# Stacked attention in a four-layer decoder: eight rows per dimension, one copy for both tiles, maxima and zeros in a slot of their own

## The chip, the core and the metric

The kernel runs on one NeuronCore of a Trainium2 chip. The metric is device time in microseconds of one execution. Beside the times stands one profiled execution, whose trace is quoted below.

## What is computed

A decoder of four layers works on `x` of 8 sequences of 128 tokens with 128 features, and on a context of the same shape. Each layer is self attention (of four kinds), cross attention with 16 heads of 8 dimensions, and a feed-forward net (of four kinds), each with a layer norm ahead and a residual behind. Five of the eight attentions go through the function that is changed: the cross attentions of all four layers, and the self attention of layer 3, which has a fixed sparse mask. For one head they compute

```
q, k, v = xn @ Wq + bq, ctx @ Wk + bk, ctx @ Wv + bv
p = softmax(q @ k.T * scale + bias_or_mask)
x = x + concat_heads(p @ v) @ Wo + bo
```

## The kernel before

All data stays in on-chip memory after the loads at the start. The stages run one behind the other, each in a block of its own with one program per engine, and engines wait for each other by semaphores.

**Stacks.** `stacked_attention` (L458) computes scores in bf16 on TensorE at nearly float32 accuracy. Queries and keys are split into three bf16 parts (high, middle, low), and the products of parts that matter are summed in one contraction: for each of the 8 dimensions of a head, six rows lie below each other in a *query stack* and a *key stack*, row i with query part `QUERY_PARTS[i]` and key part `KEY_PARTS[i]` (L44 to L46). One head takes 48 rows. Heads are worked in pairs, one in partitions 0 to 63 (tile t = 0) and one in 64 to 127 (t = 1). `scores(b, h)` (L598, matmuls in L632) makes the scores of batch b for half h of the eight pairs, contracting over the 48 rows.

**Maxima.** DVE takes the maximum of each score row (`largest`, L942), POOL splits it into three parts (`split`, L864 to L870), TensorE transposes them (`turn_peaks`, L644), and ACT copies the result to `peaksT` (`take_peaks`, L772). `turned(b, h)` (L647, matmuls in L665) computes the scores again in turned form and subtracts the maxima in the same contraction: from batch 2 on, SP copies the three parts of the maxima into three rows below the 48 of each tile (L566), against which the key stack holds rows of minus one, so that 51 rows are contracted. In batches 0 and 1 separate matmuls (L673) subtract them. ACT takes the exponential (L784), TensorE weighs the values (L692).

**How the stacks are filled.** Part m of a half h of the batches goes from `query_parts` into every row that holds it. One DMA copies one part, for one row number, for one tile: 64 partitions, 64 KB (L539). There are 6 x 2 such copies per half, 24 per stage. SP issues those of tile 0 and ACT those of tile 1, each behind the step that makes its part: the high part of half 0 by ACT (L499), the others by DVE (L891 to L900, the low part by L900). In the cross stages the key stack is filled ahead, during an earlier stage (`stack_ahead`, L455, 12 copies of 128 KB; `ones_ahead`, L448, two copies of minus ones). In L3's self stage the keys are copied beside the queries in the same way (L526), which makes 24 copies on each queue.

**Order of work around the start of a stage.** TensorE ends the query products (L721), then runs filler matmuls that keep it busy (`keep_busy`, L328: 32 of them in a cross stage, 20 in L3's self stage, where bf16 identity is multiplied by itself), and then `scores(0, 0)`, which waits for the copies of half 0. ACT issues its copies, then loads the table for the exponential (L814) and waits for the first maxima (L772). In L0's cross stage it computes three small things (L809 to L813) in between.

Of the kernel before, what the change touches and what calls it, by code (L numbers as in the profile page):

```python
# [42 lines left out]

QUERY_PARTS = (0, 0, 1, 0, 2, 1)  # L44
KEY_PARTS = (0, 1, 0, 2, 0, 1)
TERMS, PARTS = 6, 3  # L46
ROUND = 12582912.0
# [50 lines left out]
def build(nc, packs, x_dram, ctx_dram, out_dram):  # L98
    with ExitStack() as ctx:
        def sb(name, shape, dt=F32):  # L100
            return ctx.enter_context(nc.sbuf_tensor(name, shape, dt))
# [6 lines left out]
        for p, parts in COLUMNS.items():  # L108
            at = 0
# [37 lines left out]
        peaksT = sb("peaksT", [128, 2, T], BF16)  # L147
# [18 lines left out]
        P, A, V, G = Steps(), Steps(), Steps(), Steps()  # L166
# [183 lines left out]
        def half(ap, h):  # L350
            return ap[:, HB * h:HB * h + HB]
# [27 lines left out]
        TILE = 64  # L379
        stack_rows = TERMS * HD  # L380
        query_stack, own_stack = (flat_all(scratch[:, 4 * j:4 * j + 4]).bitcast(BF16).rearrange(
# [16 lines left out]

        ahead_copies = [(m, term, t) for m in range(PARTS) for term in range(TERMS) if KEY_PARTS[term] == m for t in range(2)]
        ahead = {  # L400
# [14 lines left out]
        def as_rows(part):  # L415
            return part.rearrange("p (b t) -> p b t", b=B)
# [19 lines left out]
        def values_ahead(pool, pack, wait):  # L436
# [5 lines left out]
            last.then_inc(pool_done, G.step("ahead_values"))  # L442

        def ones_ahead(queue, pack):
            stack = ahead[pack]["stack"]
            for t in range(2):
                first = TILE * t + stack_rows
                queue.dma_start(stack[first:first + PARTS].rearrange("m q (c b) t -> m (q c) (b t)", b=2),  # L448
                                minus_ones[:]).then_inc(keys_ahead, 16)

        def stack_ahead(queue, pack, copies):

            for m, term, t in copies:
                queue.wait_ge(parts_ahead, ahead_count(pack, m))
                queue.dma_start(ahead[pack]["stack"][TILE * t + term:TILE * t + stack_rows:TERMS],  # L455
                                as_rows(ahead[pack]["parts"][m])[TILE * t:TILE * t + TILE]).then_inc(keys_ahead, 16)

        def stacked_attention(pack, q, k, scale, q_b=None, k_b=None, wv=None, vb=None, ob=None, values=values,  # L458
                              self_attention=False, mask=None, keep=None, bias=None, prepare=False):

            made = [] if wv is None else ["v0", "v1"]
# [13 lines left out]
            def placed(b):  # L475

                return 32 * (len(range(direct + (direct + b) % 2, B, 2)) * n + (b - direct) // 2 + 1)

# [32 lines left out]

            def tile_of(stack, t, p, b, rows=stack_rows):
                return stack[TILE * t:TILE * t + rows, p, b]

            def stack_keys_of(queue, m, h, t):

                if m == 0:
                    queue.wait_ge(act_done, A.after("khigh"))
                elif m == 1:
                    queue.wait_ge(vec_done, V.after("kmid"))  # L520
                else:
                    queue.wait_ge(pool_done, G.after("klow"))
                for term in range(TERMS):
                    if KEY_PARTS[term] == m:
                        rows = slice(TILE * t + term, TILE * t + stack_rows, TERMS)
                        queue.dma_start(key_stack[rows, :, HB * h:HB * h + HB],  # L526
                                        half(key_parts[TILE * t:TILE * t + TILE, m], h)).then_inc(
                            keys_stacked_second if h else keys_stacked, 16)

            def stack_queries_of(queue, m, h, t):  # L530
# [5 lines left out]
                for term in range(TERMS):  # L536
                    if QUERY_PARTS[term] == m:
                        rows = slice(TILE * t + term, TILE * t + stack_rows, TERMS)
# [4 lines left out]
            def stack_copies(queue, t):  # L543

                for h in range(2):
                    for m in range(PARTS):
                        stack_queries_of(queue, m, h, t)
                        if not early:
                            stack_keys_of(queue, m, h, t)

            with nc.Block() as block:
                @block.sync
                def _(sync):
                    if not early:
                        for t in range(2):
                            first = TILE * t + stack_rows
                            sync.dma_start(key_stack[first:first + PARTS].rearrange("m q (c b) t -> m (q c) (b t)", b=2),
                                           minus_ones[:]).then_inc(keys_stacked, 16)
                    stack_copies(sync, 0)
                    if not early:  # L560
                        ones_ahead(sync, "L3")
                    for b in range(direct, B):
                        sync.wait_ge(peaks_copied, done + b + 1)
                        for t in range(2):
                            first = TILE * t + stack_rows
                            sync.dma_start(query_stack[first:first + PARTS, :, b],  # L566
                                           peaksT[TILE * t:TILE * t + PARTS * HH, b % 2]).then_inc(
                                peaks_placed[b % 2], 16)
                        if not early:
                            at = 12 * (b - direct) // (B - direct)  # L570
                            stack_ahead(sync, "L3", ahead_copies[at:12 * (b + 1 - direct) // (B - direct)])

                @block.tensor
                def _(pe):
# [23 lines left out]
                    def scores(b, h):  # L598

                        if b == 0 and h == 0:  # L600
                            if early:
                                pe.wait_ge(keys_ahead, 16 * (2 * TERMS + 2) * (ahead[pack]["n"] + 1))
                            else:
                                pe.wait_ge(keys_stacked, 16 * (2 * TERMS + 2))
                        if b == HB and h == 0 and not early:
                            pe.wait_ge(keys_stacked_second, 16 * 2 * TERMS)
                        if b == 0 and h == 0:
# [39 lines left out]
                    def turned(b, h):  # L647
# [14 lines left out]
                        rows = stack_rows if b < direct else stack_rows + PARTS  # L662
                        for i in range(HB):
                            for t in range(2):
                                last = pe.matmul(by_batch(4 + t)[:, i],  # L665
                                                 tile_of(key_stack, t, HB * h + i, b, rows),
                                                 tile_of(query_stack, t, HB * h + i, b, rows),
                                                 start=b >= direct or i == 0, stop=b >= direct)
# [95 lines left out]
                def _(act):  # L764
# [32 lines left out]
                    if early:  # L797
                        act.wait_ge(keys_ahead, 16 * (2 * TERMS + 2) * (ahead[pack]["n"] + 1))
# [305 lines left out]
        def latent_stage(scale, causal):  # L1104
# [33 lines left out]
            with nc.Block() as block:  # L1138
# [66 lines left out]
                def _(vec):  # L1205
                    vec.memset(ln_eps[:], LN_EPS)
                    vec.memset(ones[:], 1.0)
                    vec.memset(minus_ones[:], -1.0)
                    vec.memset(peak_parts[:], 0.0)
                    vec.memset(half_pi[:], float(np.pi / 2))  # L1210
# [1373 lines left out]
```

## Time and profile before

| | |
|---|---|
| time, median of 3 runs | 808.57 us (807.09 to 810.55) |
| the profiled execution's own time | 812.91 us |
| its span, first to last instruction | 811.0 us |
| mean granted clock of TensorE in it | 0.786 |
| busy, share of the span | TensorE 72%, DVE 66%, ACT 41%, POOL 25% |
| DMA, mean over the span | 36 GB/s, 20483 packets |

In rows of the trace, times are microseconds from the start of the span, PE is TensorE's matmul side and PEld its weight loads, SPq and ACTq are instructions that issue DMAs. An instruction's row ends in square brackets with the idle time of its engine before it and what ended that.

### The profile page before, as it was taken

What the parts mean: (1) busy time and instruction counts of PE and PEld (TensorE: products, weight loads), DVE (VectorE), ACT (ScalarE), POOL (GpSimd) and SP (SyncE); (2) the same over time, 40 slices, a digit from 0 to 9 for tenths busy, and PEclk for the clock granted to TensorE, in tenths of its full rate; (3) what the DMA queues carried; (4) which work ended last, traced back from release to release, by engine and by line L of the source; (5) the groups of instructions that cost most, each with busy time, mean ns of one, the idle gap of its engine ahead of it and who ended that gap; (6) DMA issues with size and microseconds to landing.
All of it is one profiled execution on the core that took longest, in us unless ns stands there. A gap on an engine that the chain in (4) does not pass through costs nothing. (4 is left out here: it accounts for less than half of the span.)

```text
span 811.0 us, 14146 instructions
## 1 busy us (share of the span) xinstructions
PE 587.6 (72%) x5569; PEld 321.8 (40%) x5578; DVE 532.5 (66%) x1035; ACT 331.7 (41%) x540; POOL 199.2 (25%) x280
## 2 busy tenths in 40 slices
PE   5899979875482379756644588579996777788664
PEld 2265545543331335423333335343334434444423
DVE  4889958784778467688100057667666688679577
ACT  3136652474575124445233214643331145214435
POOL 1885631210115312012000002002662432111020
PEclk9899989688795596765555585979999998889685
DMA  9400111100001120000200020000000411020000
GB/s 361 210 1 0 41 44 48 34 4 1 0 0 51 31 79 5 3 1 26 58 2 2 2 61 22 3 1 1 1 0 6 153 44 49 11 70 4 2 1 26
DMA packets 20483, 29.57 MB, mean 36 GB/s; under 512 B 3330, under 2 KB 16706, under 8 KB 19778
## 3 DMA queue, kind: packets, MB, share of 16 engines
q1 hardware_dynamic: 15234, 23.96, 8.7%
q10 hardware_dynamic: 5184, 4.72, 1.9%
q8 instruction: 44, 0.72, 0.4%
q14 instruction: 21, 0.17, 0.1%
HBM read 11.56 MB, written 0.52 MB: 15 GB/s over the span
## 5 line engine op out<-in xcount | busy, mean ns | idle before, releaser
L942 DVE TENSOR_REDUCE stack_max<-psum 128x8 f32<-128x1024 f32 x80 | 94.9, 1215 | 37.5 <-PE psum L632 36.3
L784 ACT ACTIVATE probsT<-psum 128x1024 f32<-128x1024 f32 x64 | 65.7, 1026 | 42.2 <-PE psum L665 22.6
L328 PE MATMUL psum<-ident 128*128 128x512 bf16 x308 | 74.2, 399 | 5.7 <-PEq L2104 1.9
L864 POOL CAST peak_parts<-stack_max 128x16 bf16<-128x16 f32 x40 | 8.8, 221 | 238.4 <-DVE stack_max L942 238.4
L2142 PE MATMUL psum<-scratch,weights_L 128*32 128x8 f32 x1016 | 37.7, 212 | 37.0 <-ACT scratch L2184 37.0
L2345 PE MATMUL psum<-normedT_padded,weights_L 128*128 128x512 f32 x128 | 61.0, 619 | 0.1
L2110 DVE TENSOR_TENSOR residual<-residual,psum 128x1024 f32<-128x1024 f32 x1 | 1.2, 1221 | 78.0 <-PE psum L2155 78.0
L328 PEld LDWEIGHTS psum<-ident 128*128 128x128 bf16 x308 | 31.3, 103 | 46.6 <-issue 16.6
L665 PE MATMUL psum<-scratch 51*128 51x128 bf16 (+1 forms) x640 | 39.3, 256 | 14.4 <-ACT probsT L784 11.0
L347 POOL TENSOR_TENSOR residual<-residual,weights_L 128x1024 f32<-128x1024 f32 x7 | 15.9, 2272 | 126.3 <-DVE normed L312 87.7
L2142 PEld LDWEIGHTS psum<-scratch,weights_L 128*32 128x32 f32 x1016 | 25.7, 141 | 53.3 <-ACT scratch L2184 50.3
L2184 ACT ACTIVATE scratch<-psum 128x8 f32<-128x8 f32 x128 | 22.8, 178 | 58.9 <-PE psum L2142 56.1
L2325 POOL TENSOR_TENSOR scratch<-scratch 128x512 f32<-128x512 f32 x28 | 35.5, 1273 | 40.7 <-DVE scratch L2293 40.7
L632 PE MATMUL psum<-scratch 48*128 48x128 bf16 x640 | 37.4, 252 | 7.6 <-DVE stack_max L942 5.5
L1172 POOL TENSOR_TENSOR scratch<-scratch,weights_C 128x512 f32<-128x512 f32 x32 | 36.9, 1179 | 18.7 <-PE psum L1325 18.7
L692 PE MATMUL psum<-probsT,mean_values 128*18 128x128 f32 x768 | 38.4, 330 | 1.9 <-ACT probsT L784 1.6
L2394 ACT ACTIVATE scratch<-psum,weights_L 128x512 f32<-128x512 f32 x32 | 22.0, 687 | 41.2 <-PE psum L2345 41.2
L665 PEld LDWEIGHTS psum<-scratch 51*128 51x128 bf16 (+1 forms) x640 | 23.0, 109 | 31.1 <-issue 14.4
L2283 DVE SCALAR_TENSOR_TENSOR scratch<-psum,weights_L,scratch 128x512 f32<-128x512 f32 x32 | 23.8, 750 | 17.1 <-ACT scratch L2394 17.0
L632 PEld LDWEIGHTS psum<-scratch 48*128 48x128 bf16 x640 | 23.5, 110 | 28.4 <-issue 21.4
L2345 PEld LDWEIGHTS psum<-normedT_padded,weights_L 128*128 128x128 f32 x128 | 23.6, 195 | 27.3 <-issue 24.1
L1325 PE MATMUL psum<-scratch 128*128 128x512 f32 x64 | 33.7, 656 | 1.0 <-POOL scratch L1172 1.0
(369 smaller groups left out, 1265.2 us busy)
## 6 DMA issues: line engine op xcount, KB each, us to landing
scratch<-scratch SPq DMA_DIRECT2D x72, 64.0 KB
scratch<-scratch ACTq DMA_DIRECT2D x72, 64.0 KB
scratch<-scratch SPq DMA_DIRECT2D x28, 128.0 KB
weights_L<-in_L SPq DMA_DIRECT2D x1, 3160.0 KB, 19.5
weights_L<-in_L SPq DMA_DIRECT2D x1, 2561.0 KB, 25.1
weights_L<-in_L SPq DMA_DIRECT2D x1, 1958.0 KB, 13.6
weights_L<-in_L SPq DMA_DIRECT2D x1, 1476.0 KB, 6.9
scratch<-ternary_L SPq DMA_DIRECT2D x10, 128.0 KB
```

The costliest lines, as they stand in the source:

```text
L328: pe.matmul(by_batch(n), ident16[:], over_batches(ident16[:], HB), start=True, stop=True)
L632: last = pe.matmul(by_batch(2 * h + t)[:, i], tile_of(query_stack, t, HB * h + i, b), tile_of(key_stack, t, HB * h + i, b), start=alone, s ...
L665: last = pe.matmul(by_batch(4 + t)[:, i], tile_of(key_stack, t, HB * h + i, b, rows), tile_of(query_stack, t, HB * h + i, b, rows), start= ...
L692: last = pe.matmul(psum[LAT * i:LAT * i + 2 * (HD + 1), sums_bank(b), h * T:(h + 1) * T], values[:, b, 2 * i + h if grouped else HB * h + ...
L784: act.activation(flat(probsT[:, heads]), banks(4, 2) if bias is None else flat(biased_scores[:, heads]), ACT.Exp, scale=scale if bias is N ...
L942: vec.tensor_reduce(out, psum[:, 2 * h:2 * h + 2, :].rearrange("p t (i k) -> p t i k", k=T), AXIS_X, ALU.max).then_inc(half_max, 1)
L1172: last = pool.tensor_tensor(k_heads[:, 4 * g:4 * g + 4], k_rot[:, g, b:b + 1].broadcast_to([128, 4, T]), W("C", "latent_mask").unsqueeze(2 ...
L1325: last = pe.matmul(bank(quad), q_mapped[:, quad, b], k_heads[:, 4 * quad:4 * quad + 4], start=True, stop=True)
L2142: last = pe.matmul(banks(2, 2)[32 * j:32 * j + 32, t * B:(t + 1) * B], W("L2", "wh", 32 * j, 32), states[:, t - 1], start=False, stop=True ...
L2283: stt(out=gated[u % 3], in0=by_batch(2 * (u % 3)), scalar=W("L2", "experts_b", 4 * e + c, 1), in1=sig[u % 3], op0=ALU.add, op1=ALU.mult).t ...
L2325: pool.tensor_tensor(total_at, total_at, part[u % 3], ALU.add).then_inc(pool_done, G.step(f"a{u}"))
L2345: last = pe.matmul(bank(2 * (u % 3) + j), W("L2", "experts", at, 128), half(normedT, h), start=True, stop=True)
```

## The change

Each dimension now has eight rows in a stack, slots 0 to 7, so that the rows of both tiles lie at one step of 8 through all 128 partitions and a head takes 64 rows. Seven slots hold products of parts (the seventh is middle times low, which was left out so far). Slot 6 holds the maxima against minus ones; it is zero until they come. One DMA copies one part for one slot for both tiles: 128 partitions, 128 KB. A half needs seven. SP issues slots 0, 1, 5 and 4 of the queries, ACT slots 3, 2 and 7; of the keys in L3's self stage SP issues 0, 2, 3 and ACT 4, 1, 5, 7. A copy made ahead also serves both tiles, and so does that of the minus ones. The maxima of a batch come by one DMA of all of `peaksT`, whose other rows are zero. At each stage's start SP waits for the layer norm's moments (`aggr`) and copies zeros into slot 6 of the query stack; the first half waits for that copy, too. Scores and turned scores contract all 64 rows of a tile.

```
-QUERY_PARTS = (0, 0, 1, 0, 2, 1)
-KEY_PARTS = (0, 1, 0, 2, 0, 1)
-TERMS, PARTS = 6, 3
+QUERY_PARTS = {0: 0, 1: 0, 2: 1, 3: 0, 4: 2, 5: 1, 7: 1}
+KEY_PARTS = {0: 0, 1: 1, 2: 0, 3: 2, 4: 0, 5: 1, 7: 2}
+SLOTS, PEAK_SLOT, TERMS, PARTS = 8, 6, 7, 3
...
-        minus_ones = sb("minus_ones", [PARTS * 32, 2 * T], BF16)
+        minus_ones = sb("minus_ones", [128, T], BF16)
+        zeros = sb("zeros", [128, T], BF16)
...
+        def constant_rows(queue, stack, constant):
+            return queue.dma_start(stack[PEAK_SLOT::SLOTS].rearrange("r q b t -> r (q b t)"),
+                                   constant[:].unsqueeze(1).broadcast_to([128, B, T]))
+
         def ones_ahead(queue, pack):
-            stack = ahead[pack]["stack"]
-            for t in range(2):
-                first = TILE * t + stack_rows
-                queue.dma_start(stack[first:first + PARTS].rearrange("m q (c b) t -> m (q c) (b t)", b=2),
-                                minus_ones[:]).then_inc(keys_ahead, 16)
+            constant_rows(queue, ahead[pack]["stack"], minus_ones).then_inc(keys_ahead, 16)

         def stack_ahead(queue, pack, copies):
-            for m, term, t in copies:
+            for m, slot in copies:
                 queue.wait_ge(parts_ahead, ahead_count(pack, m))
-                queue.dma_start(ahead[pack]["stack"][TILE * t + term:TILE * t + stack_rows:TERMS],
-                                as_rows(ahead[pack]["parts"][m])[TILE * t:TILE * t + TILE]).then_inc(keys_ahead, 16)
+                queue.dma_start(ahead[pack]["stack"][slot::SLOTS], as_rows(ahead[pack]["parts"][m])).then_inc(
+                    keys_ahead, 16)
...
-                for term in range(TERMS):
-                    if QUERY_PARTS[term] == m:
-                        rows = slice(TILE * t + term, TILE * t + stack_rows, TERMS)
-                        queue.dma_start(query_stack[rows, :, HB * h:HB * h + HB],
-                                        half(query_parts[TILE * t:TILE * t + TILE, m], h)).then_inc(
-                            queries_stacked[h], 16)
+                for slot in slots:
+                    if QUERY_PARTS[slot] == m:
+                        queue.dma_start(query_stack[slot::SLOTS, :, HB * h:HB * h + HB],
+                                        half(query_parts[:, m], h)).then_inc(queries_stacked[h], 16)
...
                 def _(sync):
+                    sync.wait_ge(vec_done, V.after("aggr"))
+                    constant_rows(sync, query_stack, zeros).then_inc(queries_stacked[0], 16)
                     if not early:
-                        for t in range(2):
-                            first = TILE * t + stack_rows
-                            sync.dma_start(key_stack[first:first + PARTS].rearrange("m q (c b) t -> m (q c) (b t)", b=2),
-                                           minus_ones[:]).then_inc(keys_stacked, 16)
-                    stack_copies(sync, 0)
+                        constant_rows(sync, key_stack, minus_ones).then_inc(keys_stacked, 16)
+                    stack_copies(sync, (0, 1, 5, 4), (0, 2, 3))
...
-                        for t in range(2):
-                            first = TILE * t + stack_rows
-                            sync.dma_start(query_stack[first:first + PARTS, :, b],
-                                           peaksT[TILE * t:TILE * t + PARTS * HH, b % 2]).then_inc(
-                                peaks_placed[b % 2], 16)
+                        sync.dma_start(query_stack[PEAK_SLOT::SLOTS, :, b], peaksT[:, b % 2]).then_inc(
+                            peaks_placed[b % 2], 16)
...
-                            pe.wait_ge(queries_stacked[b // HB], 16 * 2 * TERMS * (n + 1))
+                            pe.wait_ge(queries_stacked[b // HB], 16 * (TERMS + (b == 0)) * (n + 1))
...
-                    stack_copies(act, 1)
+                    stack_copies(act, (3, 2, 7), (4, 1, 5, 7))
```

What moves is the list of DMAs on the two queues. On SP, in L0's cross stage and at the end of the stage before it, stood (scratch holds the stacks and the parts, ternary_L parts made ahead; a row shows the destination's shape and how often the row repeats):

```order
L455 DMA scratch<-ternary_L 8x8x1024 x10
L455 DMA scratch<-scratch 8x8x1024 x2
L448 DMA scratch<-minus_ones 3x32x256 x2
L1138 UNCONDITIONAL_BRANCH
L552 UNCONDITIONAL_BRANCH
L539 DMA scratch<-scratch 8x8x512 x12
L566 DMA scratch<-peaksT 3x8x128 x12
```

and now stands:

```order
L457 DMA scratch<-ternary_L 16x8x1024 x5
L457 DMA scratch<-scratch 16x8x1024 x2
L447 DMA scratch<-minus_ones 16x64x128
L1133 UNCONDITIONAL_BRANCH
L552 UNCONDITIONAL_BRANCH
L447 DMA scratch<-zeros 16x64x128
L540 DMA scratch<-scratch 16x8x512 x8
L563 DMA scratch<-peaksT 16x8x128 x6
```

Twelve copies of 8 rows have become eight of 16 rows, twelve of the maxima six, and a copy of zeros stands in front.

On ACT, in the same stage, from the root of the layer norm to the first maxima, stood:

```order
L322 ACTIVATE rstd<-moments,ln_eps 128x8
L342 COPY normedT_padded<-psum 128x4x128 x2
L499 ACTIVATE scratch<-psum,weights_L 128x512
L539 DMA scratch<-scratch 8x8x512 x12
L809 ACTIVATE scratch<-psum,weights_L 128x1024
L811 ACTIVATE small<-weights_L 128x1
L813 ACTIVATE small<-small 128x1
L814 ACT_TABLE_LOAD
L772 CAST peaksT<-psum 128x128
```

and now stands:

```order
L323 ACTIVATE rstd<-moments,ln_eps 128x8
L343 COPY normedT_padded<-psum 128x4x128 x2
L503 ACTIVATE scratch<-psum,weights_L 128x512
L540 DMA scratch<-scratch 16x8x512 x6
L804 ACTIVATE scratch<-psum,weights_L 128x1024
L806 ACTIVATE small<-weights_L 128x1
L808 ACTIVATE small<-small 128x1
L809 ACT_TABLE_LOAD
L767 CAST peaksT<-psum 128x128
```

Twelve issues have become six; nothing else has moved on ACT.

## Rows read from the trace of the kernel before

**Rows 1.** Waits of the whole span (us, times, longest); who waited for L539.

```profile
PE psum L632 <- DMA scratch<-scratch: 2.1, 3, 1.1
...
  PE psum L628: 0.6, 1
```

**Rows 2.** Timeline at the start of L0's cross stage: start, duration, instructions, idle before.

```profile
127.81 0.64 DVE L305 BATCH_NORM_AGGREGATE moments<-stats 128x2 f32<-128x6 f32 x8
...
134.03 7.07 PE L328 MATMUL psum<-ident 128*128 128x512 bf16 x32
...
134.08 8.56 SPq L539 DMA_DIRECT2D scratch<-scratch  x12
134.09 9.77 ACTq L539 DMA_DIRECT2D scratch<-scratch  x12
...
135.57 0.69 DVE L900 TENSOR_TENSOR scratch<-normed,scratch 128x512 bf16<-128x512 f32 x1
...
142.19 0.62 PE L632 MATMUL psum<-scratch 48*128 48x128 bf16 x16 [1.09 <-DMA scratch<-scratch]
...
146.16 0.28 PE L644 MATMUL psum<-ident,peak_parts 128*128 128x128 bf16 x1 [0.72 <-POOL peak_parts L870]
146.51 0.27 ACT L772 CAST peaksT<-psum 128x128 bf16<-128x128 f32 x1
```

**Rows 3.** Timeline at the start of L1's cross stage; of SPq its first six copies.

```profile
291.71 4.47 SPq L539 DMA_DIRECT2D scratch<-scratch  x6
...
291.74 7.07 PE L328 MATMUL psum<-ident 128*128 128x512 bf16 x32
...
292.97 0.69 DVE L900 TENSOR_TENSOR scratch<-normed,scratch 128x512 bf16<-128x512 f32 x1
...
299.23 0.62 PE L632 MATMUL psum<-scratch 48*128 48x128 bf16 x16 [0.42 <-DMA scratch<-scratch]
```

**Rows 4.** Timeline at the start of L2's cross stage, then of L3's.

```profile
485.20 0.62 PE L632 MATMUL psum<-scratch 48*128 48x128 bf16 x16 [0.58 <-DMA scratch<-scratch]
...
707.09 4.15 SPq L539 DMA_DIRECT2D scratch<-scratch  x6
...
714.75 0.38 PE L628 MATMUL psum<-contextT,ident 128*128 128x512 bf16 x1 [0.56 <-DMA scratch<-scratch]
```

**Rows 5.** Timeline at the start of L3's self stage.

```profile
644.25 0.59 PE L625 MATMUL psum<-mask,ident 128*128 128x512 bf16 x2
...
649.01 0.27 ACT L772 CAST peaksT<-psum 128x128 bf16<-128x128 f32 x1 [0.65 <-PE psum L644]
```

**Rows 6.** DMA view, 640 to 646 us (busy tenths; queue: packets, MB, share), then whole span.

```profile
DMA  4555555555555555455555455555555555555556
...
q10 hardware_dynamic: 582, 0.53, 26.9%
q1 hardware_dynamic: 574, 0.52, 26.9%
...
q10 hardware_dynamic: 5184, 4.72, 1.9%
```

**Rows 7.** Issues of copies on ACT's queue: ns least/median/most, first and last start.

```profile
L539 ACTq DMA_DIRECT2D scratch<-scratch x60: 622/717/1492, 134.1 to 715.4; - x60
```

**Rows 8.** DMA view, 733 to 736 us, where the maxima alone are copied.

```profile
q1 hardware_dynamic: 108, 0.02, 3.8%
```

**Rows 9.** Matmuls and weight loads of 48 rows, weight loads of 128 rows (ns least/median/most).

```profile
L632 PEld LDWEIGHTS psum<-scratch x640: 92/95/148, 142.2 to 748.6; 48*128 48x128 bf16 x160
L632 PE MATMUL psum<-scratch x640: 212/225/312, 142.2 to 748.6; 48*128 48x128 bf16 x160
...
L328 PEld LDWEIGHTS psum<-ident x308: 95/98/151, 127.4 to 776.8; 128*128 128x128 bf16 x154
```

**Rows 10.** Loops of L1's and L2's stages, first to last exponential: length, busy time, clock, DMA.

```profile
305.04:334.56 29.52, 25.23 (x451) 15.69 (x453) 21.73 (x42) 15.89 (x22) 5.29 (x26) 0.67 0.02 5
491.06:519.89 28.83, 23.15 (x451) 14.77 (x453) 21.73 (x42) 15.89 (x22) 5.24 (x26) 0.77 0.02 5
```

More of the change, by code:

```diff
@@ L396, in build @@
         stack_at = lambda j: flat_all(scratch[:, j:j + 4]).bitcast(BF16).rearrange("p (q b t) -> p q b t", q=HH, b=B)
-        ahead_copies = [(m, term, t) for m in range(PARTS) for term in range(TERMS) if KEY_PARTS[term] == m for t in range(2)]
+        ahead_copies = [(m, slot) for m in range(PARTS) for slot in KEY_PARTS if KEY_PARTS[slot] == m]
         ahead = {
@@ L475, in placed @@
             def placed(b):
-                return 32 * (len(range(direct + (direct + b) % 2, B, 2)) * n + (b - direct) // 2 + 1)
+                return 16 * (len(range(direct + (direct + b) % 2, B, 2)) * n + (b - direct) // 2 + 1)
             done_grouped = B * stages_so_far["grouped"]
@@ L510, in peaks_bank, with tile_of, stack_keys_of @@
                 return 6 + b % 2 if grouped and b != 2 else 7
-            def tile_of(stack, t, p, b, rows=stack_rows):
-                return stack[TILE * t:TILE * t + rows, p, b]
-            def stack_keys_of(queue, m, h, t):
+            def tile_of(stack, t, p, b):
+                return stack[TILE * t:TILE * t + TILE, p, b]
+            def stack_keys_of(queue, m, h, slots):
                 if m == 0:
@@ L522, in stack_keys_of, with stack_queries_of @@
                     queue.wait_ge(pool_done, G.after("klow"))
-                for term in range(TERMS):
-                    if KEY_PARTS[term] == m:
-                        rows = slice(TILE * t + term, TILE * t + stack_rows, TERMS)
-                        queue.dma_start(key_stack[rows, :, HB * h:HB * h + HB],
-                                        half(key_parts[TILE * t:TILE * t + TILE, m], h)).then_inc(
+                for slot in slots:
+                    if KEY_PARTS[slot] == m:
+                        queue.dma_start(key_stack[slot::SLOTS, :, HB * h:HB * h + HB], half(key_parts[:, m], h)).then_inc(
                             keys_stacked_second if h else keys_stacked, 16)
-            def stack_queries_of(queue, m, h, t):
+            def stack_queries_of(queue, m, h, slots):
                 if m == 0 and h == 0:
@@ L535, in stack_queries_of, with stack_copies @@
                     queue.wait_ge(vec_done, V.after(f"{('qhigh', 'qmid', 'qlow')[m]}{h}"))
-                for term in range(TERMS):
-                    if QUERY_PARTS[term] == m:
-                        rows = slice(TILE * t + term, TILE * t + stack_rows, TERMS)
-                        queue.dma_start(query_stack[rows, :, HB * h:HB * h + HB],
-                                        half(query_parts[TILE * t:TILE * t + TILE, m], h)).then_inc(
-                            queries_stacked[h], 16)
-            def stack_copies(queue, t):
+                for slot in slots:
+                    if QUERY_PARTS[slot] == m:
+                        queue.dma_start(query_stack[slot::SLOTS, :, HB * h:HB * h + HB],
+                                        half(query_parts[:, m], h)).then_inc(queries_stacked[h], 16)
+            def stack_copies(queue, query_slots, key_slots):
                 for h in range(2):
                     for m in range(PARTS):
-                        stack_queries_of(queue, m, h, t)
+                        stack_queries_of(queue, m, h, query_slots)
                         if not early:
-                            stack_keys_of(queue, m, h, t)
+                            stack_keys_of(queue, m, h, key_slots)
             with nc.Block() as block:
@@ L601, in scores @@
                             if early:
[L602 removed]
+                                pe.wait_ge(keys_ahead, 16 * (TERMS + 1) * (ahead[pack]["n"] + 1))
                             else:
[L604 removed]
+                                pe.wait_ge(keys_stacked, 16 * (TERMS + 1))
                         if b == HB and h == 0 and not early:
[L606 removed]
+                            pe.wait_ge(keys_stacked_second, 16 * TERMS)
                         if b == 0 and h == 0:
@@ L665, in turned @@
                                 last = pe.matmul(by_batch(4 + t)[:, i],
-                                                 tile_of(key_stack, t, HB * h + i, b, rows),
-                                                 tile_of(query_stack, t, HB * h + i, b, rows),
+                                                 tile_of(key_stack, t, HB * h + i, b),
+                                                 tile_of(query_stack, t, HB * h + i, b),
                                                  start=b >= direct or i == 0, stop=b >= direct)
@@ L797, in _ @@
                     if early:
-                        act.wait_ge(keys_ahead, 16 * (2 * TERMS + 2) * (ahead[pack]["n"] + 1))
+                        act.wait_ge(keys_ahead, 16 * (TERMS + 1) * (ahead[pack]["n"] + 1))
                     ln_scalar(act)
@@ L1208, in _ @@
                     vec.memset(minus_ones[:], -1.0)
+                    vec.memset(zeros[:], 0.0)
                     vec.memset(peak_parts[:], 0.0)
```

7 lines of the change are left out of this document (3 added, 4 removed).

## The prediction

> **What bounds the kernel now.** I read the list of waits first, to see whether transfers hold anybody up at all. The copies that build the stacks are named once there: the first score matmuls (L632) wait for them three times, 2.1 us in all, and the view of the copies' own line adds one wait of the bias matmul L628, 0.6 us [rows 1]. No other engine is shown waiting for a copy of the stacks, of the maxima or of the minus ones. So of a span of 811.0 us about 2.7 us is what the copies cost in the open; everything else about them is hidden, and the first thing to ask is by what.
>
> That is seen in the timeline of the start of each of the five attention stages. In L0's cross stage both queues begin to copy at 134.08, as soon as the high part of the queries exists. TensorE meanwhile runs 32 filler matmuls (L328) from 134.03 for 7.07 us, to 141.10, and its first scores start at 142.19: idle for 1.09 us, ended by a DMA [rows 2]. In L1's the filler ends at 291.74 + 7.07 = 298.81 and the scores start at 299.23, 0.42 us behind it [rows 3]. In L2's the gap is 0.58 us, in L3's cross stage 0.56 us [rows 4]. In L3's self stage the mask matmul follows its filler at 644.25, and its row names no idle time: no gap [rows 5]. The filler is the floor that the copies can't get under.
>
> Why the copies arrive so late is in the DMA view. While copies flow without pause, the 16 DMA engines are at 0.5 in slice after slice, and the two queues take 26.9% each [rows 6]. The ACT queue's 72 copies made 5184 packets, 72 each [rows 6]: 64 of 1 KB (64 partitions, 64 KB) and 8 small ones, which I read as one closing packet per engine. Eight engines full and eight idle is what fits all three.
>
> **The change, part by part.** *The copies of the query parts, cross stages.* SP issues 8 in place of 12, ACT 6 in place of 12, so that a half needs 7 copies (SP 4, ACT 3) in place of 12. An issue takes 0.72 us (median; the longest 1.49) [rows 7]. A copy is now 128 KB over 16 rows of the stack. No row shows an SBUF copy that spans 16 rows, so I bound it: with 16 engines it takes as long as one does now (each engine still has 8 packets of 1 KB), with 8 engines twice as long. I take the first, because the number of closing packets now equals the number of destination rows, 8 (8x8x512 in the order of the instructions), and the change makes that 16 (16x8x512). The Trainium skill, page "DMA: Bandwidth & Descriptors", section "Why a DMA increments its semaphore by 16 and not by 1", states that a copy takes the largest number up to 16 that divides the slowest dimension of both patterns. By that rule, too, it is 8 before and 16 after; the trace agrees with its 8, and no row here can show its 16. By the rule alone the rival of eight engines, below, would have no chance and the sum would be the same.
>
> When do the copies land then? The last copy of a half waits for the low part. In L1's stage that is ready at 292.97 + 0.69 = 293.66 [rows 3]; with an issue of 0.72 the queue is done at 294.4. Today the sixth SP copy is issued by 291.71 + 4.47 = 296.18 and the scores start 3.05 us later [rows 3]; with full engines that lag is an upper bound, and the largest of its kind is 3.5 us, in L3's cross stage (711.24 to 714.75) [rows 4]. So 297.9 at the latest, against a filler that ends at 298.81. In L0's the low part is ready at 135.57 + 0.69 = 136.26 [rows 2], and 136.26 + 0.72 + 3.5 = 140.5, against 141.10. In L3's cross stage the low part comes 1.95 us behind the first issue, as in L1's (293.66 - 291.71), so 707.09 + 1.95 + 0.72 + 3.5 = 713.3, against a filler that ends 0.56 ahead of 714.75, at 714.19 [rows 4]. L2's stage has the steps of L1's, and I give it the same slack. All four gaps close, with 0.6 to 0.9 us to spare: **1.09 + 0.42 + 0.58 + 0.56 = 2.65 us**. What is next behind is the filler, and it isn't touched.
>
> *Does L0's 1.09 us get through?* ACT is busy issuing from 134.09 for 9.77 us, then computes, loads its table and takes the first maxima at 146.51 with no idle time in that row, while TensorE's transpose of them (L644) ends at 146.44 [rows 2]. Both limits stand together there. Six issues fewer free ACT by 6 x 0.72 = 4.3 us sooner, so TensorE's chain alone decides, and the gap passes on in full.
>
> *L3's self stage.* Each queue goes from 24 copies to 14. ACT is free some 10 x 0.72 = 7.2 us earlier, but its first maxima at 649.01 followed a TensorE instruction by 0.65 us of idling [rows 5], and the scores start behind the filler. Zero. If the filler went, the copies would be what is waited for.
>
> *The zeros and the minus ones.* New is one copy of zeros per stage, SP's first, behind the layer norm's moments (and in the self stage the minus ones behind it); the minus ones made ahead are one copy in place of two. Each is 1024 pieces of 256 bytes, 64 per engine on 16 engines. The maxima show what such a piece costs: 108 packets took 3.8% of 16 engines in 3 us, 17 ns each [rows 8]. So 64 take 1.1 us; priced like a 1 KB packet (26.9% of 16 engines in 6 us by 582 packets, 44 ns [rows 6]) 2.8 us. Queued behind it on SP are the first part copies, and in L0's stage the moments are done at 127.81 + 0.64 = 128.45, 5.6 us ahead of the first part copy at 134.08 [rows 2]. Zero, and with that cover gone up to 2.8 us a stage.
>
> *The maxima.* Six issues per stage in place of twelve, 16 rows in place of 2 x 3. One issue saved, priced like that of a copy, brings the rows 0.72 us sooner [rows 7]; nobody waits for them now. Zero. *The copies made ahead* (7 for 12) lie beside other stages and aren't waited for: zero. *TensorE.* Scores contract 64 rows for 48 or 51. A 48-row matmul takes 225 ns and its weight load 95; a weight load of 128 rows takes 98 [rows 9]. Zero. *DVE* clears one small tile more while the first load is under way: zero.
>
> **Sum.** The profiled execution took 812.91 us by its own time (span 811.0 and 1.9 around it); less 2.65 that is 810.26. It stands 4.34 above the median of the runs, 808.57, so on that scale I say **805.9**, 0.33% less. A measurement of this kernel can tell about 0.5%, 4 us, from no change: this is below it.
>
> **The rivals.**
>
> *The clock.* TensorE's clock goes between 1.2 GHz (0.5) and 2.4 GHz (1.0). The loop of L1's stage took 29.52 us at a mean granted clock of 0.67, L2's, the same work, 28.83 at 0.77: 0.7 us for a tenth [rows 10]. At full clock L0's, L1's and L2's would gain about 2.3 + 2.3 + 1.6 = 6.2 us. For it: TensorE's mostly idle stretch between filler and loop gets 0.4 to 1.1 us shorter, and the clock was granted at half in all three loops behind such a stretch. Against: the stretch stays. In L0's stage it runs from 141.10 to the first turned scores after 146.51 [rows 2], 5.4 us, most of it maxima on DVE. Time 805.9 - 6.2 = 799.7.
>
> *Still eight engines (slower).* If a 16-row copy runs on 8 engines, the engines have 14 copies' work per half where they have 12. At today's rate (582 + 574 packets, 72 a copy, are 16 copies in 6 us, 0.37 us each [rows 6]) the scores start 0.75 us later than today, in four stages 3.0 us: 811.6. It decides from the point at which a copy takes 12/7 = 1.7 times what it does now. For it: no row shows 16 engines on such a copy. Against: the 8 closing packets for 8 rows.
>
> *Eaten up.* The scores start earlier, but the loops give it back, paced by DVE and by the clock, and nothing comes out: 808.6. This is also the case in which the change does not do what it says for the end of the filler.
>
> **How the numbers follow.** Chances: forecast 0.66, clock 0.11, eight engines 0.11, eaten up 0.12. The three runs of before lie 3.5 us apart, so the forecast's own case spreads by about 2 us either way. Faster by over 0.5% is below 804.5: nearly all of the clock's case and a fifth of the forecast's, 0.24. Slower by over 0.5% is above 812.6: about half of the eight engines' case and a little of the others, 0.08. The rest, 0.68, is within 0.5%. The range leaves out the far part of the clock's case and that of the eight engines: 801.5 to 810.8.
>
> **What would show it.** Right: in the list of waits no L632 or L628 waits for a DMA; the first scores follow the filler at once in all five stages; the DMA share between first copy and last is well over 0.5; ACT's table load sits some 4 us earlier against the filler in the cross stages; loops unchanged but for the clock. Eight engines: the share stays at 0.5 and the gaps grow. Clock: the loops' rows show more than 0.8. The prediction is wrong if any new wait for a copy of the zeros, or of the maxima, appears, or if the time leaves the range with the gaps closed.

## The result, and the profile after

| | before | after |
|---|---|---|
| median, 4 runs each on one chip | 809.17 us (807.09 to 810.55) | 801.20 us (796.95 to 802.59) |
| profiled execution, its own time | 812.91 us | 802.59 us |
| its span; mean granted clock | 811.0 us; 0.786 | 800.8 us; 0.807 |

The ratio is 0.9895, 95% interval 0.9855 to 0.9936 (that of the two medians is 0.990): faster by about 8 us, where 2.7 were forecast. The time lies 0.3 us below the range. Ratios count fast runs alone: an execution over 1.5% above its kernel's fastest is left out, which here happened to two of one kernel, that with 32 rows below.

The rows that answer to [rows 1, 9] come from the view of the score line (L628 after the change: duration ns least/median/most, then what its engine waited for in us and times):

```profile
L628 PEld LDWEIGHTS psum<-scratch x640: 92/94/148, 141.1 to 738.4; 64*128 64x128 bf16 x160
L628 PE MATMUL psum<-scratch x640: 216/216/312, 141.1 to 738.4; 64*128 64x128 bf16 x160
  issue: 17.1, 42
  DVE stack_max L937: 12.0, 12
```

No DMA is left in the list, nor in the list of waits of the whole span, but for the first load of `x`. A matmul of 64 rows lasts 216 ns in the median; the same kernel contracting 48 rows (first experiment) has 216/216/312, too. The timeline at the starts of L0's and L1's cross stages answers to [rows 2, 3]:

```profile
134.12 7.07 PE L329 MATMUL psum<-ident 128*128 128x512 bf16 x32
134.17 5.60 SPq L540 DMA_DIRECT2D scratch<-scratch  x8
140.91 1.28 ACT L809 ACT_TABLE_LOAD   x1
141.12 0.62 PE L628 MATMUL psum<-scratch 64*128 64x128 bf16 x16
145.36 0.27 ACT L767 CAST peaksT<-psum 128x128 bf16<-128x128 f32 x1 [3.17 <-PE psum L640]
...
290.32 7.07 PE L329 MATMUL psum<-ident 128*128 128x512 bf16 x32
290.38 5.12 ACTq L540 DMA_DIRECT2D scratch<-scratch  x6
295.53 1.28 ACT L809 ACT_TABLE_LOAD   x1 [5.18 <-DVE psum L1061]
297.32 0.62 PE L628 MATMUL psum<-scratch 64*128 64x128 bf16 x16
```

The filler ends at 141.19 and 297.39 and the first scores stand right behind it, with no idle time in their rows. ACT is loading its table by then or has it, and in L0's stage it waits 3.17 us for TensorE, where before it had no idle time there [rows 2]. While the copies flow, in L1's stage (292 to 300 us; columns as in [rows 6]):

```profile
DMA  9999999999999999999999999999999999999995
...
DMA packets 1925, 1.75 MB, mean 218 GB/s; under 512 B 220, under 2 KB 1925, under 8 KB 1925
...
q1 hardware_dynamic: 1061, 0.96, 62.5%
q10 hardware_dynamic: 864, 0.79, 48.9%
```

The 16 engines are busy 90% or more in every slice but the last (the shares of the two queues count their packets apart, which overlap, and so make more than 100%). So far all is as forecast. Most of the rest of the gain is in the loops of the five stages, first exponential to the last batch's (length; busy time of PE, PEld, DVE, ACT, POOL; granted clock; DMA share; GB/s). Before, in L0's cross, L3's self and L3's cross stage (L1's and L2's are [rows 10]):

```profile
148.02:180.56 32.54, 26.25 (x451) 16.47 (x453) 25.68 (x50) 19.40 (x25) 5.27 (x26) 0.66 0.02 4
...
650.10:687.35 37.25, 29.23 (x483) 15.05 (x481) 32.64 (x38) 17.36 (x28) 10.91 (x27) 0.93 0.16 48
722.07:761.62 39.55, 31.14 (x488) 16.01 (x489) 33.27 (x38) 17.61 (x27) 5.00 (x24) 0.85 0.02 4
```

After, L0, L1, L2, L3's self, L3's cross:

```profile
146.44:177.63 31.19, 23.03 (x451) 14.75 (x453) 25.67 (x50) 19.51 (x24) 5.62 (x27) 0.78 0.04 8
302.64:330.81 28.17, 22.09 (x451) 13.89 (x452) 21.61 (x42) 15.99 (x21) 5.62 (x27) 0.82 0.04 9
483.92:512.07 28.15, 22.24 (x451) 14.04 (x453) 21.61 (x42) 15.89 (x21) 5.22 (x26) 0.81 0.04 10
643.60:680.83 37.23, 29.41 (x483) 15.10 (x482) 32.61 (x38) 17.36 (x27) 10.89 (x27) 0.93 0.22 57
713.72:751.41 37.69, 29.26 (x483) 15.32 (x488) 32.90 (x38) 17.62 (x28) 4.99 (x24) 0.90 0.03 7
```

The same numbers of matmuls, the same busy time of DVE and ACT, but a clock of 0.78 to 0.82 for 0.66 to 0.77 in the first three, and PE's busy time shorter by 3.2, 3.1 and 0.9 us. The five loops together take 162.4 us for 167.7. The spans of the two profiled executions differ by 10.2 us; the four gaps (2.65) and the loops (5.3) make 7.9 of it. The rest lies between these places and was not followed up: the stretch from the end of L1's loop to the start of L2's is 3.4 us shorter after the change, but from profile to profile of all the kernels here it varies between 152.5 and 156.5 us.

Where the clock comes back is seen in windows cut at its steps, in L1's loop, before:

```profile
303.20:320.30 17.10, 15.94 (x239) 9.95 (x241) 11.95 (x15) 7.16 (x11) 3.35 (x17) 0.50 0.02 4
320.30:330.50 10.20, 7.05 (x179) 4.59 (x177) 9.50 (x24) 6.94 (x9) 2.48 (x12) 1.00 0.02 5
```

and after:

```profile
303.30:310.10 6.80, 6.55 (x98) 4.09 (x98) 5.18 (x5) 2.84 (x5) 1.53 (x8) 0.50 0.01 2
310.10:327.20 17.10, 11.99 (x300) 7.87 (x296) 14.73 (x33) 10.45 (x14) 3.66 (x18) 1.00 0.06 13
```

In both the clock falls to 1.2 GHz near the loop's start: before at 303.20, 1.84 us ahead of the first exponential, after at 303.30, 0.66 us behind it. It stays there for 17.1 us before and for 6.8 after.

### The profile page after: what moved, and what is told of

It is laid out like the page before. It is cut to its first block and busy times, and to the rows that moved or that the text cites. A ratio compares the mean times of both kernels' runs of the same rounds, so it can differ in the third digit from the quotient of the medians.

```text
span 800.8 us, 14046 instructions
## 1 busy us (share of the span) xinstructions
PE 576.6 (72%) x5569; PEld 316.9 (40%) x5578; DVE 531.4 (66%) x1036; ACT 331.7 (41%) x540; POOL 198.5 (25%) x280
## 5 line engine op out<-in xcount | busy, mean ns | idle before, releaser
L660 PE MATMUL psum<-scratch 64*128 64x128 bf16 x640 | 36.1, 240 | 14.9 <-ACT probsT L779 11.3
L628 PE MATMUL psum<-scratch 64*128 64x128 bf16 x640 | 34.8, 239 | 5.5 <-DVE stack_max L937 5.5
L687 PE MATMUL psum<-probsT,mean_values 128*18 128x128 f32 x768 | 36.0, 315 | 2.1 <-ACT probsT L779 1.6
L2279 DVE SCALAR_TENSOR_TENSOR scratch<-psum,weights_L,scratch 128x512 f32<-128x512 f32 x32 | 23.8, 749 | 17.1 <-ACT scratch L2390 17.0
L660 PEld LDWEIGHTS psum<-scratch 64*128 64x128 bf16 x640 | 21.4, 103 | 30.5 <-issue 15.1
L628 PEld LDWEIGHTS psum<-scratch 64*128 64x128 bf16 x640 | 21.4, 103 | 24.7 <-issue 17.1
```

Source lines behind the costliest of these rows:

```text
L628: last = pe.matmul(by_batch(2 * h + t)[:, i], tile_of(query_stack, t, HB * h + i, b), tile_of(key_stack, t, HB * h + i, b), start=alone, s ...
L660: last = pe.matmul(by_batch(4 + t)[:, i], tile_of(key_stack, t, HB * h + i, b), tile_of(query_stack, t, HB * h + i, b), start=b >= direct ...
L687: last = pe.matmul(psum[LAT * i:LAT * i + 2 * (HD + 1), sums_bank(b), h * T:(h + 1) * T], values[:, b, 2 * i + h if grouped else HB * h + ...
L2279: stt(out=gated[u % 3], in0=by_batch(2 * (u % 3)), scalar=W("L2", "experts_b", 4 * e + c, 1), in1=sig[u % 3], op0=ALU.add, op1=ALU.mult).t ...
```

## Experiments

Two theories stood for the faster loops. **R**: the 64 contracted rows bring the clock back sooner. **S**: the copies do, by the shorter idle stretch ahead of the scores. Edits are against the changed kernel except where said. Ratios are to the kernel before on the same chip.

**The rows taken back.** Slots and copies stay, a tile's contraction ends after 48 or 32 rows.

```
-                return stack[TILE * t:TILE * t + TILE, p, b]
+                return stack[TILE * t:TILE * t + 48, p, b]
```

> The changed kernel, but scores and turned scores contract only the first 48 of a tile's 64 rows (dimensions 6 and 7 of each head are left out of the contraction); every copy stays as it is. Theory R (with 64 rows in each of the two tiles the clock comes back sooner in the loops): the first scores follow the filler at once, as in the changed kernel, but the loops go back to those of the kernel before: at half clock for some 17 us in the cross stages of L0, L1 and L2, the five loops together 167 us in place of 162, the time about 806, 0.4% under the kernel before. Theory S (the loops gained because the scores start sooner after the filler): loops together 162 us and the time 801, as in the changed kernel.

> As the run with 48 rows, with 32 rows contracted per tile (dimensions 4 to 7 left out). Theory R: loops as long as with 48 rows or longer, the half clock held at least as long, time 806 or more. Theory S: 801, loops 162 us.

48 rows: 807.49 us, ratio 0.9978 (0.9947 to 1.0009). 32 rows: 820.11 us, 1.0136 (1.0082 to 1.019). The loops of L0 to L2 with 48 rows:

```profile
145.98:178.21 32.23, 25.57 (x451) 15.93 (x453) 25.69 (x50) 19.50 (x25) 5.60 (x27) 0.69 0.04 8
302.63:331.60 28.97, 23.03 (x451) 14.65 (x453) 21.73 (x42) 15.98 (x21) 5.60 (x28) 0.76 0.04 9
486.54:516.10 29.56, 25.16 (x451) 15.61 (x453) 21.73 (x42) 15.87 (x21) 5.20 (x26) 0.67 0.04 9
```

and L1's with 32 rows:

```profile
301.64:332.27 30.63, 28.69 (x451) 18.18 (x449) 21.98 (x42) 15.98 (x21) 5.70 (x28) 0.50 0.04 9
```

With 48 rows no wait for a copy is left, as after the change, and the loops of L0 to L2 are together as long as before (90.8 us for 90.9, and 87.5 with 64 rows). With 32 rows the clock does not come back at all in these three. S falls: closing the gaps alone is worth 0.2%, with an interval that holds zero. L3's cross loop is an exception: with 48 rows it kept what it had gained (37.68 us, 39.55 before), and with the rows alone on the kernel before it is 37.67 us, too. Which part brought it stays open; what the rows bring is read from L0 to L2, 3.4 of the 5.3 us.

**The copies taken back, the rows kept.** One DMA per tile again, SP for tile 0 and ACT for tile 1, 14 per half.

```
...
-                        queue.dma_start(query_stack[slot::SLOTS, :, HB * h:HB * h + HB],
-                                        half(query_parts[:, m], h)).then_inc(queries_stacked[h], 16)
...
+                        queue.dma_start(query_stack[TILE * t + slot:TILE * t + TILE:SLOTS, :, HB * h:HB * h + HB],
+                                        half(query_parts[TILE * t:TILE * t + TILE, m], h)).then_inc(queries_stacked[h], 16)
...
```

> The changed kernel, but each part copy is again one DMA per tile, SP those of tile 0 and ACT those of tile 1, 8 destination rows and 64 KB each, 14 per half; the 64 contracted rows, the zeros and the single copy of the maxima stay. Theory R: the waits for copies come back in four cross stages, 14 copies in place of 12, so 0.4 to 1.8 us each and some 5 us in all, but the loops stay at 162 us together: time about 806. Theory S: loops go back to 167 us as well, time about 811. In both the DMA engines are at about half while copies flow.

815.01 us, ratio 1.0061 (1.0033 to 1.0088): slower than either theory said. In the list of waits the scores and the bias matmul wait for copies again; L1's scores start 1.35 us late. The loops of L0 to L2 are as short as after the change, while L3's two are not:

```profile
PE psum L629 <- DMA scratch<-scratch: 5.0, 3, 2.4
...
PE psum L625 <- DMA scratch<-scratch: 1.3, 1, 1.3
```

```profile
300.30 0.62 PE L629 MATMUL psum<-scratch 64*128 64x128 bf16 x16 [1.35 <-DMA scratch<-scratch]
```

```profile
147.61:179.18 31.57, 23.44 (x451) 14.80 (x453) 25.77 (x50) 19.38 (x24) 5.19 (x25) 0.78 0.04 8
306.10:333.83 27.73, 20.35 (x451) 13.18 (x453) 21.64 (x42) 15.87 (x22) 5.25 (x26) 0.90 0.04 9
490.00:518.14 28.14, 21.74 (x451) 13.88 (x453) 21.63 (x42) 15.87 (x21) 5.20 (x26) 0.83 0.04 10
651.20:690.84 39.64, 33.45 (x483) 16.56 (x482) 32.74 (x38) 17.45 (x27) 10.24 (x24) 0.80 0.22 57
726.83:766.35 39.52, 31.30 (x483) 16.20 (x488) 33.12 (x38) 17.73 (x28) 4.97 (x24) 0.82 0.03 7
```

Without the joint copies, 14 copies per half lose some 13 us against the change (1.0061 - 0.9895, of 809). In its profile 5.0 + 1.3 = 6.3 us of that are waits, and 2.4 + 1.8 us are L3's two loops, whose clock fell to 0.80 and 0.82; why it fell there, and the rest, was not followed up. R holds for L0 to L2, but with these 14 copies the rows do not make the kernel faster.

**The rows alone, on the kernel before.** Its 24 copies a stage (12 per half) stay; rows 48 to 63 of each tile are filled, and all 64 contracted.

```
...
+        def constant_rows(queue, stack, constant, t):
+            return queue.dma_start(stack[TILE * t + stack_rows:TILE * t + TILE].rearrange("r q b t -> r (q b t)"),
+                                   constant[:].unsqueeze(1).broadcast_to([128, B, T]))
...
+                    sync.wait_ge(vec_done, V.after("aggr"))
+                    for t in range(2):
+                        constant_rows(sync, query_stack, zeros, t).then_inc(queries_stacked[0], 16)
...
```

> The kernel before, with its 24 copies per half, but with the contraction over 64 rows: the 13 or 16 missing rows are filled with zeros on the query side and minus ones on the key side, which add nothing to any score. Theory R (the 64 contracted rows bring the clock back sooner in the loops, whatever the copies do): the four gaps ahead of the first scores stay as before (1.09, 0.42, 0.58, 0.56 us or a little more), the loops of L0 to L2 come down from 32.5, 29.5 and 28.8 to about 31.2, 28.2 and 28.2 us, and the time is about 803 us (ratio near 0.993). Theory S (the gain needs the single copies, since it is the idle stretch ahead of the scores that decides on the clock): the loops stay and the time is about 809 us (ratio 1.00).

806.53 us, ratio 0.9969 (0.9946 to 0.9991). Its waits for copies (2.1 us before [rows 1]), and the loops of L0 to L2:

```profile
PE psum L636 <- DMA scratch<-scratch: 2.6, 3, 1.0
```

```profile
148.29:179.70 31.41, 22.97 (x451) 14.59 (x453) 25.68 (x50) 19.40 (x24) 5.26 (x26) 0.80 0.02 4
305.41:333.41 28.00, 21.61 (x451) 13.83 (x453) 21.73 (x42) 15.89 (x22) 5.35 (x26) 0.84 0.02 5
488.26:516.00 27.74, 20.84 (x451) 13.47 (x453) 21.64 (x42) 15.89 (x21) 5.22 (x26) 0.88 0.02 5
```

The loops are those of the changed kernel (87.2 us together, 90.9 in the kernel before), although 13 or 16 of the 64 rows hold only zeros against minus ones: R holds for the loops. This kernel leaves no dimension out of the scores, and nor does the kernel before; so it is not what the runs with 48 and 32 rows leave out that makes the difference. But the time came down by 2.5 us, not by the 5 expected.

**Between, and again.** 56 rows in place of 64; and the changed kernel unaltered.

```
-                return stack[TILE * t:TILE * t + TILE, p, b]
+                return stack[TILE * t:TILE * t + 56, p, b]
```

> The changed kernel with 56 contracted rows in place of 64; the rows of dimension 7 are left out of the scores. Theory R: between 48 rows (807.5 us) and 64 (801.2), about 804 us, with batch one to two of the grouped loops still at 5.6 us in some stages and at 4.9 in others. If there is a step between 48 and 64 rather than a slope, it is at one of the two ends. Theory S: as with 64 rows, 801 us.

> The changed kernel once more, unaltered: 801 us (ratio 0.990, as in its first four runs), the loops of L0 to L2 at 31, 28 and 28 us, with the stretches at half clock moved by some us from one profile to the next.

56 rows: 807.84 us, 0.9987 (0.9968 to 1.0006), as with 48, and not halfway as expected. In its profile the loops of L0 and L2 are at a clock of 0.68 and 0.67, but L1's is at 0.84 (27.97 us), as with 64 rows. Again: 801.16 us, 0.9913 (0.9894 to 0.9933), 6 runs: the result repeats.

**Fillers among the first scores**, so that TensorE idles less ahead of the loop (L0 to L2), with 64 rows and with 48.

```
-                    for b in range(2):
-                        scores(b, 0)
-                        scores(b, 1)
+                    scores(0, 0)
+                    scores(0, 1)
+                    if grouped:
+                        if prepare:
+                            pe.wait_ge(act_done, A.after("mean"))
+                        keep_busy(pe, 4, 5)
+                    scores(1, 0)
+                    if grouped:
+                        keep_busy(pe, 4, 3)
+                    scores(1, 1)
+                    if grouped:
+                        keep_busy(pe, 4, 3)
```

> The changed kernel, with filler matmuls (5, 3 and 3 of 0.22 us) in TensorE's three idle stretches between the first four scores and the first transpose of the maxima, in the cross stages of L0, L1 and L2 only. Theory R (what the loops gained is clock): the half clock that sets in at 146.3, 303.3 and 480.8 in the changed kernel is put off or missing, the first batches take under 5 us in place of 5.78 and 4.9, the three loops get 1.5 to 2.5 us shorter each, time about 795. The other theory (the clock there only follows, the loops are paced by DVE and ACT): loops 31.2, 28.2 and 28.2 as in the changed kernel, time 801 or, as the fillers are in the way, a little more.

> The run with fillers between the first scores, contracting 48 of 64 rows (dimensions 6 and 7 of each head left out of the contraction). If the number of rows matters only for how soon the clock comes back after a fall, this run's three loops equal those of the run with fillers and 64 rows, wherever the fall is missing. If 48 rows let the clock fall in the loop itself, they are 1 us or more longer each, with half clock inside the loops, and the time is some 5 us above that run.

64 rows: 799.44 us, 0.9873 (0.9845 to 0.9901). 48 rows: 804.67 us, 0.9929 (0.9901 to 0.9958). The loops of L0 to L2 with 64 rows:

```profile
145.92:177.42 31.50, 23.10 (x451) 14.76 (x452) 25.58 (x50) 19.51 (x25) 5.61 (x27) 0.78 0.04 8
300.00:327.08 27.08, 19.68 (x451) 12.47 (x452) 21.54 (x42) 15.99 (x21) 5.62 (x27) 0.94 0.05 10
479.60:506.61 27.01, 19.72 (x451) 12.70 (x452) 21.54 (x42) 15.99 (x21) 5.60 (x27) 0.94 0.04 9
```

and with 48:

```profile
143.67:174.10 30.43, 21.05 (x451) 13.33 (x453) 25.59 (x50) 19.51 (x24) 5.61 (x28) 0.89 0.04 9
298.30:326.84 28.54, 23.67 (x451) 14.82 (x452) 21.73 (x42) 16.00 (x21) 5.61 (x27) 0.74 0.05 9
481.18:510.22 29.04, 23.54 (x451) 14.81 (x453) 21.73 (x42) 16.00 (x21) 5.61 (x27) 0.76 0.04 9
```

With 64 rows L1's and L2's loops gain 1.1 us each by the fillers, L0's nothing, and the time misses the 795 us of theory R; its ratio overlaps that of the change without fillers. With 48 rows L1's and L2's loops still fall to 0.74 and 0.76. L0's went the other way in these two profiles (0.89 with 48 rows, 0.78 with 64), so a single loop of a single execution decides nothing. Over all executions the mean granted clock is 0.797 with 48 rows and 0.814 with 64, and the 64 rows are worth 5 us here, too.

**Shorter fillers.** The copies land sooner, so the filler ahead of the first scores could shrink: 32 to 29 in cross stages and 20 to 6 in L3's self stage; 20 to 6 alone; and that with the fillers among the scores.

```
-                        keep_busy(pe, 7, 20)
+                        keep_busy(pe, 7, 6)
...
-                        keep_busy(pe, 1, 32)
+                        keep_busy(pe, 1, 29)
```

> The changed kernel with shorter fillers: 29 matmuls in place of 32 ahead of the cross stages' scores, 6 in place of 20 in L3's self stage. The copies of the first half land 0.7 to 1.1 us before the filler ends (296.64 against 297.39 in L1's stage, 140.13 against 141.2 in L0's), so if the filler alone is the floor each cross stage starts 0.66 us sooner, 2.6 us together, and L3's self stage up to 2.7 us sooner: time about 796. The other theory: the filler is what holds the clock at full through the starts, and a shorter one brings half clock earlier; then the loops get longer by 1 us or more each and the time stays at 801 or rises.

> The changed kernel with the filler of L3's self stage cut from 20 to 6 matmuls, the cross stages as they are. In the run with all fillers cut, that stage's scores started 19.45 us behind the moments in place of 22.47, and its loop was 1.0 us longer. If that stage's gain was the whole of what the cut of the fillers gave: time about 799, the same as there; if the cuts in the cross stages gave it: 801.

> Both together. If they are independent, the gains of the two runs over the changed kernel add up: about 793 if each theory holds (6 us from the clock, 2 us from the shorter filler).

Both fillers cut: 798.93 us, 0.9861 (0.9822 to 0.99). The self stage's alone: 799.80, 0.9859 (0.9827 to 0.9892). With the fillers among the scores: **795.32 us, 0.9826 (0.9796 to 0.9856)**, the best seen. The intervals of the change itself are 0.9855 to 0.9936 and, again, 0.9894 to 0.9933. Only the last step lies below the second of them by more than a hair, and it still touches the first; so of the shorter fillers alone no gain is shown. They also cost clock in L3's self loop in two of three profiles: 38.27 us (both cut) and 38.28 us (the self stage's alone), each at 0.87, for 37.23 at 0.93; with the fillers among the scores it was 36.70 at 0.95.

## Why the prediction was wrong, and where it was right

- **The four gaps: right.** No wait for a copy is left, as "all four gaps close" said. Closing them with 48 rows gave 0.2% (interval -0.1 to 0.5%), which 2.65 us (0.33%) fits.
- **Sixteen engines on a copy: right in kind, off in size.** The share rose from 0.5 to 0.9. But "as long as one does now" (0.37 us) is not what a copy of 128 KB costs: at 218 GB/s it takes 131072 B / 218 GB/s = 0.60 us, 1.6 times as much, just under the turning point of 1.7. By these estimates the engines are busy with a half for 7 x 0.60 = 4.2 us, where 12 x 0.37 = 4.4 us stood. The issues shrank more: SP's in L0's stage took 8.56 us [rows 2] and take 5.60. That the gaps closed by the issues rather than by the engines is argued from these rows and was not tried apart.
- **ACT freed some 4 us: right.** Its table load stood at 300.56 in L1's stage, 1.75 us behind the filler's end, and stands 1.86 us ahead of it: 3.6 us. The row of before:

```profile
300.56 1.28 ACT L814 ACT_TABLE_LOAD   x1 [8.87 <-issue]
```

- **L3's self stage, zeros, minus ones, maxima: right.** The self loop is 37.23 us for 37.25, and no wait names these copies.
- **"TensorE. Scores contract 64 rows for 48 or 51 ... Zero": the step that failed.** Durations at either clock are the same, as it said; what changed is how much of the loop runs at which clock. The forecast priced the instruction and not the clock behind it. With the 64 rows, and the copies that fill them, as the only change to the kernel before, its mean clock rose from 0.792 to 0.807 and its loops in L0 to L2 fell by 3.7 us, where the forecast had zero.
- **The clock rival** (799.7, chance 0.11) came nearest, for the wrong reason. It hung on a shorter idle stretch; with 48 rows that stretch is as short and the loops of L0 to L2 did not gain. The rows bring it. That its time was met is luck.

How the two parts share the 8 us is only partly settled. Alone, the copies gave 0.2% and the rows 0.3%; together 0.9 to 1.05%. The intervals are wide enough for the parts simply to add up. The mean granted clock over all executions of a kernel says more than one profile does (loops of L0 to L2 from one profile each; clock of the kernel before on the same chip):

| kernel | loops of L0 to L2 | mean clock | of before |
|---|---|---|---|
| new copies, 48 rows | 90.8 us | 0.786 | 0.789 |
| new copies, 56 rows | 90.1 us | 0.789 | 0.792 |
| old copies, 64 rows | 87.2 us | 0.807 | 0.792 |
| the change (new copies, 64 rows), again | 88.1 us | 0.809 | 0.792 |

Of all profiles without fillers among the scores, the six with 64 rows (both of the change among them) stand at 87.2 to 88.7 us in these loops, the three with fewer (that of before among them) at 90.1 to 90.9.

Within the executions of one kernel the time falls by 376 us per 1.0 of mean clock (standard error 31; 104 executions of before, the change, 48 and 56 rows, and the rows alone). By that line, an estimate, the clock that 64 rows add is worth 5.9 us with the old copies and 6.6 with the new. Compared at one clock, the joint copies are worth 3.2 us with 48 rows and 4.0 with 64; contracting more costs 2.6 us with the new copies and 3.4 with the old, which have two more DMAs per stage then. Why the rows cost that at an equal clock was not tried. Nor do the runs show how the rows bring the clock back: the kernels with 48, 56 and 64 rows run the same matmuls for the same durations.

The Trainium skill, page "TensorE: Matmul & The Clock Gate", section "What's actually happening", has the clock set by how busy the engine has recently been. The trace agrees as far as the fillers among the scores go in L1's and L2's loops (0.82 and 0.81 to 0.94 in both; L0's stayed at 0.78). It does not account for the rows: 48 and 64 rows run the same matmuls for the same durations, and their times are 6 us apart (807.5 and 801.2).

## What to carry to other kernels

Price a change of a matmul's shape twice: by its duration at either clock, and by the share of the stage that runs at each, read from windows cut at the clock's steps. A contraction padded with zeros can be cheaper than a shorter one in a kernel that runs partly at half clock: here by 0.3% (806.53 us for 807.96). Joining copies pays where somebody waits for the last of them: undoing it cost 13 us here. But expect the bytes per second to rise much less than the number of engines.

## What the runs showed of the hardware that was not expected

Sixteen full engines copied from on-chip memory to on-chip memory at 218 GB/s; with the engines busy half of the time [rows 6] it was 176 GB/s:

```profile
DMA packets 1156, 1.05 MB, mean 176 GB/s; under 512 B 128, under 2 KB 1156, under 8 KB 1156
```

Twice the engine time moved 1.24 times the bytes. The Trainium skill, page "DMA: Bandwidth & Descriptors", section "Where 436 GB/s comes from", gives 435 GB/s as the ceiling of the ports to on-chip memory; if a copy counts there once when read and once when written, 2 x 218 = 436 would be that ceiling, an estimate that no run here tests.

With 64 rows the loops still differ from execution to execution. L0's, in the kernel with only the self stage's filler cut, stayed at the clock of before:

```profile
143.85:176.42 32.57, 25.40 (x451) 16.09 (x453) 25.68 (x50) 19.51 (x24) 5.62 (x28) 0.69 0.03 8
```
